# An expert pipeline's steps reordered: the down product after the next up product, and one PE loop for blocks 1 to 7

## The diff under test

Three things change together.

1. Blocks 1 to 7 become one loop of PE's program, with the body that blocks 3 to 7 had. So block 1, and the first half step of block 2, have a `down` and an `up` where they had `warm`. The steps are counted anew (`q`, from time step 6 on): the first six (`IDLE`) are idle ones that only PE and SP do. Their ups multiply a region of `xnT` that POOL fills with zeros, their downs an `hT` of zeros; no relu and no mix belongs to them, and the counts that PE waits for are raised beforehand (`s_hT` by 14 with a small ACT operation, `s_mix` by 8 with an existing memset of DVE, `s_xnT` by a POOL memset). The real step 0 is now q = 6, in the same time step 12.
2. In the end, PE's order in a time step is `up` of this step, first piece, `down` of the step before, second piece. ACT's relus and DVE's mix move by one half step with it; in the last block's pass ACT's `xn_here` comes behind the relus.
3. `xnT` keeps block b at place b + 1 (block 7 at place 0); the waits' values follow the new count.

```diff
+IDLE = ITERS
+BEGIN = ITERS
+TAIL = BLOCKS * ITERS
+LOOPED = TAIL - BEGIN
...
             def up_weights(q):
+                wait(sp, s_up, 2 * q)
+                sp.dma_start(w1c[:, :], w1[real(q)[1], :, :]).then_inc(s_wup, 16)
             def down_weights(q):
+                wait(sp, s_dn, q + 1)
+                sp.dma_start(w2c[:, :, :], w2[real(q)[1], :, :].rearrange("(c f) h -> f c h", c=2)).then_inc(s_wdn, 16)
+            sp.dma_start(w2c[:, :, :], w2[real(-1)[1], :, :].rearrange("(c f) h -> f c h", c=2)).then_inc(s_wdn, 16)
+            for q in range(LOOPED):
+                up_weights(q)
+                if q < LOOPED - 1:
+                    down_weights(q)
...
-            for t in (OT[:, BT:BTP], wT[:, BT:BTP], hT[:, :, :, BT:BTP], xnF[:, BT:BTP]):
+            for t in (OT[:, BT:BTP], wT[:, BT:BTP], hT[:, 0, :, :], hT[:, 1, :, BT:BTP], xnF[:, BT:BTP]):
...
+            pool.memset(xnT[:, 0:BT], 0.0).then_inc(s_xnT, 1)
...
+                to = (blk + 1) % BLOCKS
+                act.activation(xnT[:, to * BT:(to + 1) * BT], xnF[:, 0:BT], ACT.Copy).then_inc(s_xnT, 1)
...
+            act.activation(outb[:, 0, 0:1], cn[0:TT, 0:1], ACT.Copy).then_inc(s_hT, 2 * IDLE + 2)
             first_p()
...
-                        m = expert_step(blk * ITERS + j // 2)
-                        if n == 1 and m is not None and j % 2:
-                            relus(m)
+                        i = blk * ITERS + j // 2
+                        if n == 1 and expert_step(i) is not None and j % 2 == (i < TAIL):
+                            relus(expert_step(i))
...
-                    if m is not None and j % 2 == 0:
-                        mix(m)
+                    i = blk * ITERS + j // 2
+                    if expert_step(i - 1) is not None and j % 2 == (i >= TAIL):
+                        mix(expert_step(i - 1))
...
+            def up(q, d, w, *ready):
                 wait_apart(pe, met, (s_xnT, d + 1), *ready)
                 for f in range(2):
-                    wait_apart(pe, met, (s_hT, 2 * m + f - 1))
+                    wait_apart(pe, met, (s_hT, 2 * q + f + 1))
                     mm(bank[5 + f][:, 0:BT], w[:, f * 128:(f + 1) * 128],
-                       xnT[:, bass.ds(d * BT, BT)]).then_inc(s_up, 1)
+                       xnT[:, bass.ds(d % BLOCKS * BT, BT)]).then_inc(s_up, 1)
-            def up_here(m):
-                up(m, w1c, (s_wup, 16 * m))
+            def up_here(q):
+                up(q, (q + EXPERTS - IDLE) >> 3, w1c, (s_wup, 16 * q + 16))
...
-            even(ITERS, 1)
-            warm()
-            pieces(0, 0, 0)
-            odd(ITERS, 1)
-            warm()
-            pieces(0, 0, 1)
...
-            with pe.Fori(3, BLOCKS) as blk:
+            with pe.Fori(1, BLOCKS) as blk:
                 i = blk * ITERS
                 even(i, blk)
-                down_here(i - BEGIN - 1)
+                down_here(i - BEGIN)
...
-            for i in range(BLOCKS * ITERS, BEGIN + STEPS + 1):
+            for i in range(TAIL, BEGIN + IDLE + STEPS + 1):
                 c, k = turned_of(i // ITERS), i % ITERS
-                for j in range(2):
-                    m = expert_step(i - 1 + j)
-                    if m is not None:
-                        (up_there if j else down_there)(m)
-                    if c is not None:
-                        pieces(c, k, j)
+                if expert_step(i) is not None:
+                    up_there(expert_step(i))
+                if c is not None:
+                    pieces(c, k, 0)
+                down_there(expert_step(i - 1))
+                if c is not None:
+                    pieces(c, k, 1)
```

More of the change, by code:

```diff
@@ L264, in tower @@
         N_WA, N_WC = 6, 6
-        N_FIRST, N_INIT = 4, 9
+        N_FIRST, N_INIT = 4, 10
         halves = [(0, NS), (HALF, HALF + NS)]
@@ L281, in expert_step, with real @@
         def expert_step(i):
-            return i - BEGIN if 0 <= i - BEGIN < STEPS else None
-        PASSES = (BEGIN + STEPS) // ITERS + 1
+            return i - BEGIN if IDLE <= i - BEGIN < IDLE + STEPS else None
+        def real(q):
+            return (q - IDLE) // EXPERTS, (q - IDLE) % EXPERTS
+        PASSES = (BEGIN + IDLE + STEPS) // ITERS + 1
         def step_of(blk, j, g):
@@ L318, in store @@
             def store(blk):
-                sp.wait_ge(s_mix, 8 * blk + 9)
+                sp.wait_ge(s_mix, IDLE + 2 + 8 * blk + 8)
                 for t in range(TILES):
@@ L323, in store, with up_weights, down_weights @@
                     sp.dma_start(dst, outb[:, t, :]).then_inc(s_out, 16)
[L325 to L340, removed]
+            def up_weights(q):
+                wait(sp, s_up, 2 * q)
+                sp.dma_start(w1c[:, :], w1[real(q)[1], :, :]).then_inc(s_wup, 16)
+            def down_weights(q):
+                wait(sp, s_dn, q + 1)
[5 more added lines that the diff above has]
+                    down_weights(q)
+                if q - IDLE > EXPERTS and real(q)[1] == 1:
+                    store(real(q)[0] - 1)
+            for blk in range(real(LOOPED - 2)[0], BLOCKS):
                 store(blk)
@@ L598, in xn_out @@
                 act.wait_ge(s_xnF, blk + 1)
-                act.activation(xnT[:, blk * BT:(blk + 1) * BT], xnF[:, 0:BT], ACT.Copy).then_inc(s_xnT, 1)
+                to = (blk + 1) % BLOCKS
+                act.activation(xnT[:, to * BT:(to + 1) * BT], xnF[:, 0:BT], ACT.Copy).then_inc(s_xnT, 1)
             def xn_here(blk):
@@ L621, in attention_rows, with relus @@
                                ACT.Copy).then_inc(s_OT, 1)
-            def relus(m):
-                e = m % EXPERTS
-                b = m % 2 if m >= LOOPED else 0
+            def relus(q):
+                e = real(q)[1]
+                b = (q - LOOPED + 1) % 2 if q >= LOOPED else 0
                 for f in range(2):
-                    act.wait_ge(s_up, 2 * m + f + 1)
-                    wait(act, s_dn, m if m <= LOOPED else m - 1)
+                    act.wait_ge(s_up, 2 * q + f + 1)
+                    act.wait_ge(s_dn, q if q > LOOPED else q + 1)
                     act.activation(hT[:, b, f, 0:BT], bank[5 + f][:, 0:BT], ACT.Relu,
@@ L641, in _ @@
                 for j in range(POINTS):
-                    if c is not None and j == 6:
+                    if c is not None and j == 6 and blk < BLOCKS:
                         xn_here(c)
@@ L654, in _ @@
                         elif j == 6:
+                            if blk == BLOCKS:
+                                xn_here(c)
                             xn_out(c)
@@ L780, in _ @@
             dve.tensor_scalar(lamc[:, :], drec[:, :], RHO, None, ALU.mult).then_inc(s_lamc, 1)
-            dve.memset(top[:, :, :], 0.0).then_inc(s_mix, 1)
+            dve.memset(top[:, :, :], 0.0).then_inc(s_mix, IDLE + 2)
             dve.wait_ge(s_band, 16 * 2)
@@ L884, in add_bias, with mix @@
                                   in1=r, op=ALU.add).then_inc(s_acc, 1)
-            def mix(m):
-                blk, e = m // EXPERTS, m % EXPERTS
-                dve.wait_ge(s_dn, m + 1)
+            def mix(q):
+                blk, e = real(q)
+                dve.wait_ge(s_dn, q + 2)
                 before = acc
@@ L893, in mix @@
                     dve.wait_ge(s_acc, blk + 1)
-                    dve.wait_ge(s_mix, m + 1)
+                    dve.wait_ge(s_mix, q + 2)
                     before = resid[:, blk * TILES:(blk + 1) * TILES, :]
                 else:
-                    dve.wait_ge(s_mix, m + 1)
+                    dve.wait_ge(s_mix, q + 2)
                 dst = acc
@@ L1143, in _, with up_there @@
             pe.wait_ge(s_psum, 8 + NG)
-            def up(m, w, *ready):
-                d = m // EXPERTS
+            def up(q, d, w, *ready):
                 wait_apart(pe, met, (s_xnT, d + 1), *ready)
                 for f in range(2):
-                    wait_apart(pe, met, (s_hT, 2 * m + f - 1))
+                    wait_apart(pe, met, (s_hT, 2 * q + f + 1))
                     mm(bank[5 + f][:, 0:BT], w[:, f * 128:(f + 1) * 128],
-                       xnT[:, bass.ds(d * BT, BT)]).then_inc(s_up, 1)
-            def up_here(m):
-                up(m, w1c, (s_wup, 16 * m))
-            def up_there(m):
-                up(m, w1_sb[:, m % EXPERTS, :])
+                       xnT[:, bass.ds(d % BLOCKS * BT, BT)]).then_inc(s_up, 1)
+            def up_here(q):
+                up(q, (q + EXPERTS - IDLE) >> 3, w1c, (s_wup, 16 * q + 16))
+            def up_there(q):
+                d, e = real(q)
+                up(q, d + 1, w1_sb[:, e, :])
             def weights(blk):
@@ L1170, in second_bias, with down @@
                 ins.then_inc(s_b2, 1)
-            def down(m, b, w, *ready):
-                wait_apart(pe, met, (s_hT, 2 * m + 2), (s_mix, m + 1), *ready)
+            def down(p, b, w, *ready):
+                wait_apart(pe, met, (s_hT, 2 * p + 2), (s_mix, p + 1), *ready)
                 for t in range(TILES):
```

(5 more changed lines are left out.)

23 lines of the change are left out of this document (removed).

## The program it belongs to

```python
h = tok(x)                                     # (64, 45, 128)
h = h + attention(layernorm(h))                # needs z, the pseudo-inverse of a 64x64 matrix per head:
for _ in range(6):                             #   per head and sequence, 6 iterations
    xz = x @ z
    z = 0.25 * z @ (13 * I - xz @ (15 * I - xz @ (7 * I - xz)))
y = layernorm(h)
weights = softmax over the top 2 of (y @ gate_w + gate_b), 0 elsewhere
hid = relu(einsum('bsh,ehf->bsef', y, w1) + b1)          # "up", 128 -> 256, each of 8 experts
out = einsum('bsef,efh->bseh', hid, w2) + b2             # "down", 256 -> 128
h = h + einsum('bseh,bse->bsh', out, weights)            # "mix"
```

## Baseline

| | us |
|---|---|
| median of three runs | 657.82 (656.82 to 659.13) |
| the profiled execution, its own time | 663.52 |
| its span, first to last instruction | 661.7 |

### Its profile

How to read it: one execution, slowest core, us unless ns; L and a number is a source line. 1 busy time by engine, 2 the same in 40 slices (tenths; PEclk the granted TensorE clock), 3 DMA queues, 4 the chain that set the end, 5 groups by cost and what they waited for, 6 DMA issues and landing times. The chain is left out here.

```text
span 661.7 us, 40356 instructions
## 1 busy us (share of the span) xinstructions
PE 598.0 (90%) x17421; PEld 487.7 (74%) x17421; DVE 383.1 (58%) x1100; ACT 368.8 (56%) x718; POOL 312.1 (47%) x448
## 2 busy tenths in 40 slices
PE   1899999999799998998999999999999999888775
PEld 1688888887476766987887887887887888656554
DVE  4455565554365584586378587677776874522222
ACT  1355555553667375477378577677677673332332
POOL 2766666772367366356257366456556542000000
PEclk9999999999899798799699999999999999999999
DMA  2500000000000000011011111011110110000000
GB/s 60 142 16 13 11 11 19 1 2 2 3 1 3 3 0 3 28 40 34 21 51 32 32 32 52 24 41 33 43 40 29 36 43 3 12 1 12 1 13 11
DMA packets 23363, 15.74 MB, mean 24 GB/s; under 512 B 2796, under 2 KB 22788, under 8 KB 23300
## 3 DMA queue, kind: packets, MB, share of 16 engines
q1 hardware_dynamic: 21476, 12.27, 6.6%
q0 software_dynamic: 672, 2.12, 1.1%
q10 hardware_dynamic: 1152, 0.53, 0.3%
HBM read 13.44 MB, written 1.48 MB: 23 GB/s over the span
## 5 line engine op out<-in xcount | busy, mean ns | idle before, releaser
L451 POOL TENSOR_TENSOR T<-Q,W 128x368 f32<-128x368 f32 x192 | 182.5, 967 | 172.0 <-issue 149.4
L594 ACT ACTIVATE Q<-P 64x368 f32<-64x368 f32 x384 | 195.3, 508 | 92.3 <-DVE P L806 83.7
L938 PEld LDWEIGHTS bank<-P 46*46 46x46 f32 x6144 | 158.7, 124 | 41.0 <-issue 33.8
L938 PE MATMUL bank<-P 46*46 46x46 f32 x6144 | 173.1, 211 | 11.3 <-issue 4.4
L938 PE MATMUL bank<-W 46*46 46x46 f32 x6144 | 171.6, 211 | 1.7 <-issue 1.7
L938 PEld LDWEIGHTS bank<-W 46*46 46x46 f32 x6144 | 155.3, 125 | 1.4 <-issue 1.3
L796 DVE SCALAR_TENSOR_TENSOR W<-Q,bank 128x368 f32<-128x368 f32 x192 | 101.9, 531 | 29.8 <-PE bank L938 23.2
L629 ACT ACTIVATE hT<-bank,b_sb 128x360 f32<-128x360 f32 x128 | 69.6, 559 | 71.3 <-PE bank L938 68.8
L806 DVE SCALAR_TENSOR_TENSOR P<-T,bank 128x368 f32<-128x368 f32 x160 | 85.1, 532 | 37.2 <-PE bank L938 34.2
L904 DVE SCALAR_TENSOR_TENSOR acc<-bank,wt,acc 120x128 f32<-120x128 f32 x144 | 41.6, 344 | 55.6 <-PE bank L938 55.6
L938 PEld LDWEIGHTS bank<-w_sb,hT 128*128 128x128 f32 x348 | 41.0, 191 | 31.6 <-issue 31.3
(11 more groups left out here) (131 smaller groups left out, 779.8 us busy)
## 6 DMA issues: line engine op xcount, KB each, us to landing
w2c<-in_L_ffn_w SPq DMA_DIRECT2D x35, 128.0 KB
w1c<-in_L_ffn_w SPq DMA_DIRECT2D x35, 128.0 KB, 2.0
w_sb<-in_L_ffn_w POOLq DMA_DIRECT2D x2, 1024.0 KB, 7.4
pat<-in_x SPq DMA_DIRECT2D x24, 60.0 KB
out<-outb SPq DMA_DIRECT2D x24, 60.0 KB
wqkv_sb<-in_L_attn_w_qkv ACTq DMA_DIRECT2D x1, 192.0 KB, 2.8
band<-scratch SPq DMA_DIRECT2D x2, 66.1 KB
cn<-in_consts ACTq DMA_DIRECT2D x1, 72.0 KB, 2.1
```

Source lines behind the costliest of these rows:

```text
L451: pool.tensor_tensor(out=T[g], in0=Q[g], in1=W[g], op=ALU.add).then_inc(s_t[g], 1)
L594: ins = act.activation(Q[g][to, :, :], P[g][fro, :, :], ACT.Copy, scale=T_IN)
L938: return pe.matmul(out, lhsT, rhs, start=start, stop=stop, skip_group_check=True)
```

## Timing with the edit

Faster: a run takes 3.7% less time than it did.

The changed kernel takes 633.89 us, the median of four runs (632.86 to 636.46), against 658.48 (656.82 to 661.69) for the kernel before on the same chip: a ratio of 0.9627, interval 0.9578 to 0.9676, 24.6 us less. The profiled execution took 632.86 us with a span of 631.0, where before it was 663.52 with 661.7.

The account below looks back on a forecast made before the run. PE was taken to bound the kernel, losing time to relu waits in the end and late-arriving program in blocks 2 and 3. Terms: -18.0 - 0.3 + 8.6 - 13.7 + 2.1 + 0.2 = -21.1 us, from 657.8 to 636.7; range 630 to 646.

Parts of the forecast that it names:

- a pair in the end: In the end's repeats, a down and an up take 2.62 us together, where downs were 3.49 us apart.
- wait for the norm, for the weights: In steps 48 to 53, PE gets two new waits: 0.8 us for DVE's norm, 1.6 for the gate's weights.
- wait ahead of the last down: Before the very last down no up lies in between, so 1.0 us of mix is open.
- the end in all: The end: 18.0 us less behind its last piece and 0.3 less in steps 48 to 53.
- blocks 2 and 3: Blocks 2 and 3 become repeats of a body that has run, as block 4 was: 13.7 us less.
- block 1: Block 1 becomes the new loop's entry and takes 54.72 us in place of 46.11: 8.6 us more.
- registers, 42 ups: About two added address operations in each of 42 ups, at 0.05 us an up: 2.1 us more.
- Rival 1: In the end, the mix takes the relu's place as what PE waits for: 5.5 us lost, 642.2; chance 0.12.
- rival 2: The loop doesn't stay loaded; each of six returns stops and slows: +22.2 us, 680; chance 0.07.
- The prediction's second half: In blocks 2 and 3, the slow clock, 0.54 for 15 us, follows from PE's stop of some 1.55 us.
- I take block 3's whole time: Block 1 as the new loop's entry is given block 3's 54.72 us in place of 46.11.
- The lower bound of 7.2: Block 1 keeps its own milder entry; six idle steps at 1.20 us each add 7.2 us.

Follow-up runs that it names:

- The run with the end alone: The kernel before with only the new order of the end on PE, ACT and DVE; 641.6 us, ratio 0.9714 to the kernel before.
- the cut loop: The changed kernel with its loop cut in two with the same body, blocks 1 to 3 and 4 to 7; 638.08 us, ratio 0.9675.
- the run of the loop alone: The changed kernel with the old order put back in the end on PE, ACT and DVE; 653.2 us, ratio 0.9915 to the kernel before.
- the run with the later mix: The changed kernel, but at step 52 DVE makes the gate's weights ahead of the mix; 633.68 us, ratio 0.9562 to the kernel before.
- the run with the constant address: The changed kernel, but every up in the loop reads the first place of xnT at a constant address; one run, 632.36 us.

## Review

### Why the prediction was right, and where its terms were off

| term | predicted | profiled |
|---|---|---|
| a pair in the end | 2.62 | 2.63 |
| wait for the norm, for the weights | 0.8, 1.6 | 0.60, 1.46 |
| wait ahead of the last down | 1.0 | 1.05 |
| the end in all | -18.3 | -18.7 |
| blocks 2 and 3 | -13.7 | -13.8 |
| block 1 | +8.6 | +4.65 |
| registers, 42 ups | +2.1 | none seen |

**The end: right**, in the size and in the reasons. The cover that was named (the down of the step before) is the one that the rows show; the next in line were the weights, the norm and the last mix, each within 0.2 us. Rival 1 had the mix take the relu's place, from 0.05 us over the slack on. DVE's order of time in the repeats of the changed kernel shows why it didn't:

```profile
576.13 0.87 DVE L915 SCALAR_TENSOR_TENSOR acc<-bank,wt,acc 120x128 f32<-120x128 f32 x3 [1.76 <-PE bank L949]
578.76 0.87 DVE L915 SCALAR_TENSOR_TENSOR acc<-bank,wt,acc 120x128 f32<-120x128 f32 x3 [1.76 <-PE bank L949]
```

The mix is done at 577.00, and the next down starts at 577.14. It is 0.87 long in every repeat, as before, and PE waits for it only ahead of the last down, where no up lies between. The run with the end alone measures the part by itself.

**Blocks 2 and 3: right in size.** The stop is PE's program arriving late the first time. Cutting the loop brought the packets and the stops back; doubling the body brought them in every pass, which shows that rival 2's mechanism exists and that the new body stays under its point. The prediction's second half, that the slow clock follows from the stop, is shown only in part: it came behind both stops before and went with them, but block 4 of the cut loop had stops without it. Of the 7.4 us that block 3 lost, its stops were 1.53 and 0.30; the rest, 5.6, goes with a clock of 0.50 from 313.2 to 326.9 us.

**Block 1: right in sign, mis-sized.** The step that failed is "I take block 3's whole time": it carries the slow clock of block 3's entry into the new entry. The stop of 1.59 us came, but the slow stretch behind it was half as long, 6.8 us against 13.7, at the same level of 0.50. So the entry lost 50.76 - 47.29 = 3.5 us, 1.9 of them beyond the stop, where block 3's lost 7.4. How long the slow stretch lasts isn't set by the program alone: in the run of the loop alone it didn't come at all, behind a stop at the same product.

The lower bound of 7.2 was above the measured 4.65 for another reason. It prices each of six idle steps at 1.20 us because "PE has no slack there". The stretch from the warm or the down behind `even` of step 2 to the end of block 1, behind the entry and at a clock of 1.00 in both kernels, shows four of them, first before, then after:

```profile
228.73:254.25 25.52, 24.34 (x1066) 17.42 (x1059) 21.37 (x61) 19.08 (x38) 18.45 (x21) 1.00 0.00 1
```

```profile
228.30:256.75 28.45, 27.45 (x1106) 23.18 (x1107) 21.07 (x59) 19.88 (x40) 19.41 (x23) 1.00 0.13 37
```

The four idle steps added 2.93 us, not 4 x 1.20 = 4.8. In step 5 PE had waited 0.8 us for DVE before, and there the idle step cost nothing (7.77 us before, 7.76 after). The first two steps, with the entry, give the other 1.72; their slow stretch was 6.8 us long in both kernels, and the stops were 2.15 us before and 1.59 after. So the old entry was as mild as the new one, and "block 1 keeps its own milder entry" was nearer to what came than block 3's entry.

**Registers: mis-sized.** The idle time ahead of an up in blocks 4 to 7 is 0.21 to 0.25 us here, where it was 0.24 to 0.27. In PE's order of time of the changed kernel:

```profile
347.26 1.47 PE L949 MATMUL bank<-xnT,w1c 128*128 x4 [0.22 <-issue]
```

The two added operations cost nothing that can be seen: at 0.05 an up blocks 4 to 7 would be 0.3 us longer each, and they are 0.1 to 0.2 us shorter, which was not forecast. Why isn't shown.

**Before block 1**, 2.15 us less in the profiled executions are no effect of the change that I can name: the run with the end alone, which has PE's old program up to the end, reaches its first turn at 219.06, where the kernel before reaches it at 222.30. All of it lies between 160 us and block 1 (48.14 us before, 45.99 after), where a stop with no releaser, at 179 to 181 us, was 1.72 us before and 0.66 after, and the mean clock 0.93 and 0.96. That, block 1's 4.0 less than forecast, 2.8 for the registers and blocks 2 to 7, and 0.6 elsewhere, is the whole distance between the forecast of -21.1 and the -30.7 of the profiled executions. Against the medians it is 3.5. So that the median came within 2.8 us of 636.7 is in part luck: the sum was made for one execution that was 5.0 us above its median, and by the profiled executions it missed by 9.5 (642.4 against 632.86).

### What to carry to other kernels

When a loop on an engine shows blocks with the same work but different times, look at the instruction queue beside the clock: a first pass through a piece of program costs its stops and may cost a slow clock behind them. Making the special first blocks into passes of the general loop, even over idle data, pays for itself if what is added is less than that, but only while the whole body stays loaded, as here one block did and two didn't; a branch inside the loop is paid in every pass. Price what is added by whole steps, since a step with slack hides it. Where two products of a step alternate with another engine between them, put the next step's product between them, and then compute what is late next.

### What the runs showed that was not expected

The slow clock doesn't always follow a stop. Behind stops of 1.59, 1.60, 2.02, 2.04 and 2.15 us at the entry, the window of 211 to 222 us had 0.69; behind one of 1.74 at the same place it had 1.00, and so had the 11 us from a stop of 1.55 on at 216.85 in the run with the later mix, and from one of 1.94 at 216.70 in the run with the constant address. What decides is open: it isn't the length of the stop, nor zeros alone, since zeros went along with both, and no run here separates the rest.

Times of one kernel go with its mean granted clock. The run of the loop alone took 650.15 us at a mean of 0.997 and 657.9 at 0.981; the changed kernel, run again, 631.03 at 0.996 and 637.42 at 0.984. That speaks for the clock as the larger part of a spread of 6 to 8 us between runs of the same program, but no run shows it: at 0.988 and 0.989 the changed kernel still took from 633.04 to 636.76 us. A gain of 2 us is read from an undisturbed stretch rather than from medians.
